# Image loads in halves of 64 partitions on two queues, and the first pack on the second

## The chip, the cores and the metric

The kernel runs on one core of a Trainium2 chip. The metric is device microseconds for one execution. Five engines with queues of their own work side by side: TensorE (PE in the profile; its weight loads are PEld), VectorE (DVE), ScalarE (ACT), GpSimd (POOL) and SyncE (SP). They meet only at semaphores. Transfers between HBM and SBUF are issued by an engine's queue and carried out by 16 DMA engines.

## The reference

A small vision tower for 16 images of 3 x 128 x 128. Patches of 16 x 16 pixels become 64 tokens of width 64 for each image; three blocks follow.

```python
patches = x.reshape(B, C, nH, P, nW, P).transpose(0, 2, 4, 1, 3, 5).reshape(B, nH * nW, C * P * P)
h = einsum('bnp,dp->bnd', patches, conv_w.reshape(D, -1)) + conv_b     # 768 pixels -> 64
h = layer_norm(h, ln_w, ln_b) + sinusoidal_pe
h = windowed_attention(ffn(h)) + h                                     # 8 heads, window 64
h = ffn(h) + h
h = layernorm(h + attention_with_cosine_bias(h))
h = layernorm(h + rope_attention_and_mixture_of_8_experts(h))          # top 2 of 8
```

The change touches only the loads ahead of the first product, the patch embedding.

## The kernel before, in words

All activations are [128, 512] in fp32: 16 images of 64 tokens and width 64, two images' rows stacked in the partitions, with columns split into two halves g of 256. The order of each engine's instructions is written out by hand, one block an engine, and every wait is a semaphore.

The image is laid out on the host as six pieces x[k] of 128 pixels (partitions) by 1088 columns: 1024 columns of pixels and, behind them, 64 columns of the convolution's weights. Each row of a piece is 4352 bytes, a piece is 544 KB. Constants and weights come in packs of 128 rows: pack A (identity, convolution bias, centring matrix, positions, norm weights; 162 KB), pack B (first feed-forward and attention; 455.5 KB), D (the experts' up weights, `up_w`), C (the later attention blocks) and E (the experts' down weights, `down_w`).

Before, SyncE issues everything in this order: the six pieces (L247), A (L248), B (L249), D (L250), C (L251), E (L252). Each transfer adds 16 to its own semaphore when it has landed. The store at the end waits on VectorE.

TensorE first runs seven products on a tile of zeros (`stay_awake`, L270) and then takes the pieces in order. For each, `conv_products` waits for `x_loaded{k}` and adds four products (L278) to two PSUM banks, one for each column half; one `stay_awake` product stands between pieces. With the last piece the sums of the two halves are complete. ScalarE (L670) adds the bias, a column of pack A, to the first half, and VectorE (L893) to the second. TensorE centres them with a matrix of pack A (L323); ScalarE squares, VectorE sums, and the norm follows (L877, L902). Pack B is wanted next, by a small product at L327. VectorE splits `up_w` into a high and a low part (L918, L921) while TensorE works on the first feed-forward, then takes the keys (L945).

ScalarE's block begins with a wait for constants that GpSimd writes, a dummy activation that brings the table for square roots (`bring_table`, L643), a wait for pack A, and a wait for the convolution.

Of the kernel before, what the change touches and what calls it, by code (L numbers as in the profile page):

```python
# [26 lines left out]
P = 128  # L27
# [4 lines left out]
HALF = 64  # L32
COLS = B * N * D // P
HC = COLS // 2
KCH = C * PATCH * PATCH // P
# [32 lines left out]
def width(pack):  # L68
    return sum(pack.values())
# [12 lines left out]
def build(nc, x, pack_a, pack_b, pack_c, pack_d, pack_e, out):  # L82
    with ExitStack() as ctx:
        def sb(name, shape, dt=F32):
            return ctx.enter_context(nc.sbuf_tensor(name, shape, dt))
# [3 lines left out]
        def sem(name):  # L89

            if name not in made:
                made[name] = ctx.enter_context(nc.semaphore(name))
            return made[name]
# [4 lines left out]
        A = sb("pack_a_sb", [P, width(PACK_A)])  # L98
# [10 lines left out]
        def b(name):  # L109
            return Bp[:, columns(PACK_B, name)]  # L110
# [11 lines left out]
        x_sb = shared_x[:, :].rearrange("q (k c) -> q k c", k=KCH)  # L122
# [121 lines left out]
        @block.sync  # L244
        def _(sp):
            for k in range(KCH):
                sp.dma_start(x_sb[:, k, :], x[k]).then_inc(sem(f"x_loaded{k}"), 16)  # L247
            sp.dma_start(A[:, :], pack_a).then_inc(sem("pack_a_loaded"), 16)  # L248
            sp.dma_start(Bp[:, :], pack_b).then_inc(sem("pack_b_loaded"), 16)  # L249
            sp.dma_start(up_w[:, :], pack_d).then_inc(sem("up_w_loaded"), 16)  # L250
            sp.dma_start(Cp[:, :], pack_c).then_inc(sem("pack_c_loaded"), 16)  # L251
            sp.dma_start(down_w[:, :], pack_e).then_inc(sem("down_w_loaded"), 16)  # L252
            for first, last, groups in ((0, 4, 1), (4, 8, 3)):
                sp.wait_ge(sem("out_normed"), groups)
                rows = out.rearrange("(t p) n d -> t (p n) d", p=2)[first:last].rearrange("t q d -> q t d")
                sp.dma_start(rows, out_sb[:, first:last]).then_inc(sem("stored"), 16)
            sp.wait_ge(sem("stored"), 32)
# [3 lines left out]
        def _(pe):  # L261
# [9 lines left out]

            def conv_products(k):

                pe.wait_ge(sem(f"x_loaded{k}"), 16)
                for g in range(2):
                    for s in range(2):
                        first = s * COLS + g * HC
                        m = mm(PS[HALF * s:HALF * s + HALF, 4 + g, 0:HC], x_sb[:, k, 2 * COLS:XW], x_sb[:, k, first:first + HC],  # L278
                               start=(k == 0), stop=(k == KCH - 1))
                    if k == KCH - 1:  # L280
                        m.then_inc(sem("conv_summed"), 1)
# [31 lines left out]
            for k in range(KCH):  # L313
                conv_products(k)
                if k < KCH - 1:
                    stay_awake(1, 7)
# [321 lines left out]
        def _(act):  # L638
            f = nc.scalar.activation

            def bring_table(func):

                f(table_use[:, :], const(1.0), func)  # L643
# [14 lines left out]
            def gelus(name, u_banks):  # L658
                for g in range(2):
                    act.wait_ge(sem(name + "_up"), g + 1)  # L660
                    for m in range(2):
                        f(hidden[:, m, :, g * HC:(g + 1) * HC],
                          PS[:, u_banks[g]:u_banks[g] + 2, m * HC:(m + 1) * HC],
                          ACT.Gelu_apprx_tanh, bias=b("ff1_b")[:, m:m + 1]).then_inc(sem(name + "_gelu"), 1)

            act.wait_ge(sem("consts_made"), 1)
            bring_table(ACT.Sqrt)
            act.wait_ge(sem("pack_a_loaded"), 16)
# [674 lines left out]
```

## Time and profile before

| | us |
|---|---|
| median of 3 runs | 142.74 (142.62 to 142.86) |
| the profiled execution | 142.61 |
| its span, from first to last instruction | 140.8 |
| TensorE busy | 128.7 (91%) |
| VectorE busy | 93.2 (66%) |
| ScalarE busy | 62.3 (44%) |
| GpSimd busy | 18.3 (13%) |
| moved by the load queue | 7.07 MB |

The times of the profile are microseconds from the start of the span. A busy share is a mean over all stages; TensorE's includes the idle products that fill its waits. The loads stand at the head of the span, and what they set is read from the first 20 us, not from the means. The page's chain lists what the last instruction waited for, followed back to the start; an issue's time to landing runs from the start of the issuing instruction to the last of the transfer's semaphore increments.

### The profile page before, as it was taken

The page shows a single profiled execution, that of the slowest core. Times are in us where ns is not written, and L with a number is a line of the kernel's source. Part 1 is how long each engine was busy: PE and PEld are TensorE (multiplying, and loading weights), DVE is VectorE, ACT ScalarE, POOL GpSimd, SP SyncE. Part 2 cuts the span into 40 slices and gives each one's busy share as a digit, 9 for nine tenths or more (in the row PEclk, how much of TensorE's full clock was granted, in tenths as well). Part 3 has the DMA queues.
Part 4 walks back from the last instruction along what each step waited for, and adds up shares of the span by engine and source line. Part 5 has one row for each costly group of instructions (what it writes and reads, how often), then busy time and mean ns, then how long its engine had stood idle before and what let it go on. Part 6 is the DMA issues. An engine that isn't in the chain of part 4 may idle for free.

```text
span 140.8 us, 2675 instructions
## 1 busy us (share of the span) xinstructions
PE 128.7 (91%) x1082; PEld 89.1 (63%) x1089; DVE 93.2 (66%) x212; ACT 62.3 (44%) x122; POOL 18.3 (13%) x27
## 2 busy tenths in 40 slices
PE   6988999899988899999999999899999999999940
PEld 2334557346546666774777874688888788888830
DVE  0001875986995375758885517668888889698893
ACT  4001877576433184457637467746666700000000
POOL 7200051000000000000220000008991000000000
PEclk9999999999999999999999999999999999999996
DMA  5999940000000000000000000000000000000001
GB/s 172 341 398 435 410 181 0 0 0 0 5 2 0 5 0 2 0 5 0 0 0 5 0 5 0 0 0 0 0 0 0 7 0 0 0 5 23 15 0 37
DMA packets 2651, 7.22 MB, mean 51 GB/s; under 512 B 1232, under 2 KB 1360, under 8 KB 2512
## 3 DMA queue, kind: packets, MB, share of 16 engines
q1 hardware_dynamic: 2640, 7.07, 13.1%
q8 instruction: 8, 0.13, 0.4%
q14 instruction: 3, 0.02, 0.1%
HBM read 6.80 MB, written 0.26 MB: 50 GB/s over the span
## 4 chain that ended last, share of the span: by engine, by line
PE 65%; DVE 20%; DMA 6%; ACT 3%; issue 3%; SPq 2%; ACTq 0%
PE PS L630 15%; PE PS L598 8%; PE PS L599 7%; DMA shared_x<-x_dram 6%; PE PS L300 3%; DVE shifted L975 3%; DVE top L973 3%; PE PS L502 3%; PE PS L289 3%; PE PS L484 3%; PE PS L382 2%; PE PS L525 2%; DVE s L1225 2%; SPq L247 2%; PE PS L360 1%
## 5 line engine op out<-in xcount | busy, mean ns | idle before, releaser
L630 PE MATMUL PS<-down_w,shared_h 128*64 128x64 f32 (+1 forms) x246 | 24.7, 265 | 0.0
L630 PEld LDWEIGHTS PS<-down_w,shared_h 128*64 128x64 f32 (+1 forms) x246 | 20.1, 160 | 4.9 <-issue 0.4
L1169 DVE TENSOR_TENSOR shared_h<-PS,shared_f 128x512 f32<-128x512 f32 x22 | 15.1, 690 | 4.7 <-ACT shared_f L796 4.1
L598 PE MATMUL PS<-xf,up_hi 128*128 128x512 f32 x44 | 17.6, 401 | 0.5 <-DVE xf L1108 0.5
L599 PE MATMUL PS<-xf,up_lo 128*128 128x512 f32 x44 | 17.5, 397 | 0.0
L796 ACT ACTIVATE shared_f<-PS 128x512 f32<-128x512 f32 x22 | 13.2, 600 | 8.3 <-PE PS L599 8.3
L270 PE MATMUL PS<-idle_bf 128*128 128x512 bf16 x46 | 13.6, 418 | 1.8 <-POOL idle_bf L809 1.3
L853 POOL TENSOR_TENSOR r_exp<-euler,r_shift 128x64 f32<-128x64 f32 x1 | 10.6, 10589 | 23.7 <-DVE r_shift L1181 23.7
L803 ACT ACTIVATE std<-sq_sums,consts 128x2 f32<-128x2 f32 (+1 forms) x3 | 0.9, 296 | 24.5 <-DVE sq_sums L1201 24.5
L270 PEld LDWEIGHTS PS<-idle_bf 128*128 128x128 bf16 x53 | 5.1, 104 | 8.8 <-issue 4.3
L643 ACT ACT_TABLE_LOAD x8 | 10.3, 1283 | 0.8 <-PEq L1334 0.7
L973 DVE TENSOR_REDUCE top<-PS 128x8 f32<-128x512 f32 x12 | 8.3, 688 | 3.2 <-PE PS L502 1.7
L598 PEld LDWEIGHTS PS<-xf,up_hi 128*128 128x128 f32 x44 | 8.3, 189 | 2.6 <-DVE xf L1108 0.8
L599 PEld LDWEIGHTS PS<-xf,up_lo 128*128 128x128 f32 x44 | 8.3, 189 | 1.9
L713 ACT ACTIVATE probs<-PS 128x512 f32<-128x512 f32 x8 | 4.8, 597 | 10.2 <-PE PS L369 10.2
L893 DVE TENSOR_SCALAR kf<-PS,pack_a_sb 128x256 f32<-128x256 f32 x1 | 0.5, 484 | 13.3 <-PE PS L278 13.3
L360 PE MATMUL PS<-shared_h,qf 64*64 64x512 f32 x32 | 8.4, 610 | 0.4 <-DVE shared_h L950 0.4
L1225 DVE TENSOR_REDUCE s<-shared_p 128x64 f32<-128x512 f32 (+1 forms) x9 | 8.4, 938 | 0.3
L975 DVE TENSOR_TENSOR shifted<-PS,top 128x512 f32<-128x512 f32 x12 | 8.3, 692 | 0.4
L369 PEld LDWEIGHTS PS<-pack_a_sb,shifted 128*128 128x128 f32 x32 | 3.3, 140 | 7.4 <-DVE shifted L975 6.6
L849 POOL TENSOR_TENSOR qf<-shared_f 128x256 f32<-128x256 f32 x2 | 1.5, 726 | 48.8 <-DVE shared_f L1071 48.8
L278 PE MATMUL PS<-shared_x 128*64 128x256 f32 x48 | 6.8, 405 | 0.8 <-DMA shared_x<-x_dram 0.8
(176 smaller groups left out, 205.3 us busy)
## 6 DMA issues: line engine op xcount, KB each, us to landing
shared_x<-x_dram SPq DMA_DIRECT2D x6, 544.0 KB, 6.7
up_w<-pack_d_dram SPq DMA_DIRECT2D x1, 1408.0 KB, 11.8
pack_c_sb<-pack_c_dram SPq DMA_DIRECT2D x1, 779.5 KB, 12.9
down_w<-pack_e_dram SPq DMA_DIRECT2D x1, 576.0 KB, 13.8
pack_b_sb<-pack_b_dram SPq DMA_DIRECT2D x1, 455.5 KB, 9.3
out_dram<-k SPq DMA_DIRECT2D x2, 128.0 KB, 2.0
pack_a_sb<-pack_a_dram SPq DMA_DIRECT2D x1, 162.0 KB, 8.7
```

What stands on the lines that cost most here:

```text
L270: mm(PS[:, bank, 0:cols], idle_bf[:, 0:P], idle_bf[:, 0:cols], start=True, stop=True)
L360: t = mm(PS[r, 6 + w % 2, :], qf[r, w * N:(w + 1) * N], k_heads[r, w].rearrange("q h n -> q (h n)"), start=True, stop=True)
L598: mm(PS[:, UP_BANKS[n % UPBUF] + v, :], up_hi[:, at:at + P], xf[:, s, :], start=True, stop=False)
L599: t = mm(PS[:, UP_BANKS[n % UPBUF] + v, :], up_lo[:, at:at + P], xf[:, s, :], start=False, stop=True)
L630: t = mm(PS[r, LAST_BANK if last_half else bank, ex[0] * D:(ex[-1] + 1) * D], hh[:, ch, s, u * P + r.start:u * P + r.stop], down_w[:, firs ...
L643: f(table_use[:, :], const(1.0), func)
L796: f(gate[:, n % UPBUF, :], PS[:, UP_BANKS[n % UPBUF], :], ACT.Silu).then_inc(sem("gated"), 1)
L853: g_.tensor_tensor(small["exp"][:, :, :], euler[:, :, :], small["shift"][:, :, :], ALU.pow).then_inc(sem("router_exp"), 1)
L973: v.reduce_max(tops, rows, AX).then_inc(sem(name + "_top"), 1)
L975: v.tensor_tensor(shifted[:, n % 2, :].rearrange("q (b h n) -> q b h n", b=2, n=N), rows, tops.unsqueeze(3).to_broadcast([P, 2, 4, N]), AL ...
L1169: v.tensor_tensor(hh[:, ch, s, :], PS[:, UP_BANKS[n % UPBUF] + 1, :], gate[:, n % UPBUF, :], ALU.mult)\
L1225: v.reduce_sum(mixed[:, u, s, :], w.rearrange("q e d -> q d e"), AX).then_inc(sem("tile_mixed"), 1)
```

## The change

Each image piece is loaded by two transfers of 64 partitions. SyncE issues the lower halves, ScalarE the upper halves, at the head of its block and ahead of the wait for constants. Both add 16 to the piece's semaphore, and TensorE waits for 32. Pack A is issued by ScalarE after its six halves. SyncE goes on with B, D, C and E as before.

```diff
         @block.sync
             for k in range(KCH):
-                sp.dma_start(x_sb[:, k, :], x[k]).then_inc(sem(f"x_loaded{k}"), 16)
-            sp.dma_start(A[:, :], pack_a).then_inc(sem("pack_a_loaded"), 16)
+                sp.dma_start(x_sb[0:HALF, k, :], x[k, 0:HALF]).then_inc(sem(f"x_loaded{k}"), 16)
             sp.dma_start(Bp[:, :], pack_b).then_inc(sem("pack_b_loaded"), 16)
...
             def conv_products(k):
-                pe.wait_ge(sem(f"x_loaded{k}"), 16)
+                pe.wait_ge(sem(f"x_loaded{k}"), 32)
...
+            for k in range(KCH):
+                act.dma_start(x_sb[HALF:P, k, :], x[k, HALF:P]).then_inc(sem(f"x_loaded{k}"), 16)
+            act.dma_start(A[:, :], pack_a).then_inc(sem("pack_a_loaded"), 16)
             act.wait_ge(sem("consts_made"), 1)
             bring_table(ACT.Sqrt)
```

## Rows read from the trace of the kernel before

**Rows 1.** The page: the chain that ended last, by engine and by line.
```profile
PE 65%; DVE 20%; DMA 6%; ACT 3%; issue 3%; SPq 2%; ACTq 0%
```

**Rows 2.** The chain in order of time, around the image: start us, us, what.
```profile
3.19 8.82 DMA shared_x<-x_dram
...
12.05 0.68 PE PS L278 x4
...
12.81 0.48 ACT kf L670
...
13.43 1.14 PE PS L323 x8
```

**Rows 3.** Timeline of SyncE's queue: start us, us, engine line operation, tiles, count.
```profile
0.73 2.97 SPq L247 DMA_DIRECT2D shared_x<-x_dram  x6
3.74 0.50 SPq L248 DMA_DIRECT2D pack_a_sb<-pack_a_dram  x1
4.28 0.85 SPq L249 DMA_DIRECT2D pack_b_sb<-pack_b_dram  x1
...
6.00 0.44 SPq L251 DMA_DIRECT2D pack_c_sb<-pack_c_dram  x1
```

**Rows 4.** Stretches: us, busy time by engine, TensorE clock, DMA share, GB/s.
```profile
2.25:4.75 2.50, 2.50 (x8) 0.78 (x8) 0.00 (x0) 0.00 (x0) 2.13 (x8) 1.00 1.02 404
4.75:6.00 1.25, 1.25 (x9) 0.43 (x5) 0.00 (x0) 0.00 (x0) 0.00 (x0) 1.00 0.82 247
6.00:8.00 2.00, 1.47 (x12) 0.64 (x12) 0.00 (x0) 0.00 (x0) 0.00 (x0) 1.00 0.99 363
8.00:12.00 4.00, 3.75 (x26) 1.68 (x27) 0.00 (x0) 0.00 (x0) 0.00 (x0) 1.00 1.02 410
```

**Rows 5.** DMA issues: sixth piece alone, then packs; KB each, us to landing.
```profile
shared_x<-x_dram SPq DMA_DIRECT2D x1, 544.0 KB, 8.8
...
up_w<-pack_d_dram SPq DMA_DIRECT2D x1, 1408.0 KB, 11.8
...
pack_b_sb<-pack_b_dram SPq DMA_DIRECT2D x1, 455.5 KB, 9.3
...
pack_a_sb<-pack_a_dram SPq DMA_DIRECT2D x1, 162.0 KB, 8.7
```

**Rows 6.** Timeline of TensorE's products; in brackets idle time before and its releaser.
```profile
3.41 1.06 PE L270 MATMUL PS<-idle_bf 128*128 128x512 bf16 x2
4.40 1.35 PE L278 MATMUL PS<-shared_x 128*64 128x256 f32 x8
...
6.00 1.08 PE L278 MATMUL PS<-shared_x 128*64 128x256 f32 x8
...
7.94 1.08 PE L278 MATMUL PS<-shared_x 128*64 128x256 f32 x8 [0.53 <-DMA shared_x<-x_dram]
...
9.32 1.08 PE L278 MATMUL PS<-shared_x 128*64 128x256 f32 x8
...
10.66 1.08 PE L278 MATMUL PS<-shared_x 128*64 128x256 f32 x8
...
14.40 0.28 PE L327 MATMUL PS<-pack_b_sb 128*128 128x1 f32 x2
```

**Rows 7.** Timeline of ScalarE and VectorE around the loads.
```profile
0.72 1.28 ACT L643 ACT_TABLE_LOAD   x1 [0.72 <-PEq L1334]
...
12.81 0.47 ACT L670 ACTIVATE kf<-PS,pack_a_sb 128x256 f32<-128x256 f32 x1 [10.59 <-PE PS L278]
13.27 0.48 DVE L893 TENSOR_SCALAR kf<-PS,pack_a_sb 128x256 f32<-128x256 f32 x1 [13.27 <-PE PS L278]
...
17.47 0.94 DVE L918 TENSOR_SCALAR up_hi<-up_w,pack_a_sb 128x1408 fp32r<-128x1408 f32 x1
...
22.64 0.48 DVE L945 TENSOR_SCALAR kf<-PS,pack_b_sb 128x256 f32<-128x256 f32 x1 [2.51 <-PE PS L346]
```

**Rows 8.** The page: packets of all queues, by size.
```profile
DMA packets 2651, 7.22 MB, mean 51 GB/s; under 512 B 1232, under 2 KB 1360, under 8 KB 2512
```

## The prediction

> **What bounds the kernel now.** I read the page's chain first. It puts 65% of the span on TensorE and 20% on VectorE, and 6% on one transfer of the image [rows 1]. So the loads matter in one place only, and the chain in order of time says which: from 3.19 us the kernel waits 8.82 us for the sixth image piece. At 12.05 TensorE multiplies it, at 12.81 ScalarE reads the first half of the sum with the bias out of pack A, at 13.43 TensorE centres it [rows 2]. From there to the store no transfer stands on the chain, so a microsecond won or lost before L670 or L323 is a microsecond of the kernel. What must be judged is when piece six and pack A land, and whether TensorE could use an earlier landing.
>
> The second view is SyncE's own queue: six image issues in 2.97 us, pack A at 3.74, pack B at 4.28 [rows 3]. A piece costs about 0.5 us to issue (2.97 / 6). Moving it costs more: 544 KB are 557,056 bytes, at the 410 GB/s of the stretch from 8 to 12 us that is 1.36 us [rows 4]. The queue is therefore always ahead of the engines that move the bytes: the sixth piece is issued at 3.19 and lands 8.8 us later [rows 5]. Issue time is not the bound, the bytes are.
>
> The third view is the rate by stretch: 404 GB/s from 2.25, a sag to 247 from 4.75 to 6.00, 363 to 8.00, then 410 [rows 4]. Against 407 throughout, the sag loses 1.25 x 160 + 2.00 x 44 = 0.29 MB, or 0.7 us. It begins while SyncE issues pack B (0.85 us, the longest of the rows shown) [rows 3]; the trace does not say what causes it.
>
> The fourth view is TensorE's timeline. It fills with idle products to 4.47 (3.41 + 1.06), takes piece one at 4.40, piece two at 6.00, waits for piece three until 7.94, and then needs 1.34 us for a piece with its idle product (9.32 to 10.66) [rows 6]. With every piece there in time the six would start at 4.40, 6.00, 7.34, 8.68, 10.02 and 11.36. So no landing, however early, is worth more than 12.05 - 11.36 = 0.69 us; an earlier first piece is worth nothing, since the idle products fill TensorE until then.
>
> **The change part by part.**
>
> *The halves on SyncE.* Six issues of 64 rows take the place of six of 128. Between 0 (half the rows, yet a fixed cost) and half of 2.97 us is saved on SyncE, plus 0.54 us for pack A (3.74 to 4.28) [rows 3]. None of it is on the path: what follows (B, D, C, E) goes onto a queue that is full. Worth 0.
>
> *The halves and pack A on ScalarE.* Seven issues of about 0.5 us (0.43 to 0.85 by SyncE's rows) are 3.5 us at the head of ScalarE, 6 us at most. Behind them stand the table load of 1.28 us, which now starts at 0.72, and then nothing until L670: ScalarE sat idle 10.59 us before it [rows 7]. 6 + 1.5 us end well before 12.8. Cost 0; without that cover it would be 3.5 us.
>
> *The bytes of the image.* The same bytes move, in turn from two queues; if each DMA engine gets the share it had, piece six lands when all 3.34 MB have moved, as before. The bounds: sooner by the 0.7 us of the sag, if that belonged to one queue holding everything; later by 1.05 us, if the halves move at 363 GB/s (worked out under the rivals). The nearest row is the same bytes in the same kernel, 12.01 [rows 2]. I take a landing 0 to 0.2 us sooner, 0.1.
>
> *Pack A beside pack B.* This is the step that decides. Before, A stood directly behind piece six and ahead of B on one queue: it landed at 3.74 + 8.7 = 12.44, 0.43 after piece six, and B at 4.28 + 9.3 = 13.58, 1.14 after A [rows 3, 5]. So A was there 0.3 us before ScalarE was ready to use it (12.76, the product's end and the wait). After, SyncE's queue goes on to B as soon as its last half is out, while ScalarE's goes on to A; the two run side by side. Both have 128 rows, one packet each: the packets under 2 KB less those under 512 B are 1360 - 1232 = 128, A's [rows 8]. If the engines alternate by packet, A is done only when B nearly is: 0.43 + 1.14 = 1.57 us after piece six, less one packet of B (128 rows on 16 engines are 8 each, 1.14 / 8 = 0.14), say 1.43. If they alternate by bytes, after 2 x 0.43 = 0.86. If A goes first, 0.43. From piece six at 11.91 that puts A at 13.34, 12.77 or 12.34, and L670 at 13.4, 12.81 or 12.71. The first costs 13.4 - 12.81 = 0.6 us, the others 0 and -0.1. VectorE's half (L893) waits for A too, but was at 13.27 [rows 7] and moves by 0.15 only; the centring of the first half (L323) waits for L670 and moves by the full 0.6, and the second half stands behind it on TensorE. I take 0.6: the packets are alike in number, and no row shows a queue that is preferred.
>
> By the Trainium skill ("DMA: Bandwidth & Descriptors", Queues, rings and completion order) each engine goes round the queues that have work, a packet at a time. By that A is held, and the sum is +0.6; by a share in bytes it would be 0. No row before the change has two busy load queues, so nothing here tests it.
>
> *B, D, C, E.* The total is unchanged, and B lands with A. TensorE wants B at 14.40 [rows 6], 0.8 us after it lands. D lands at 16.97 and VectorE wants it at 17.47; should it be late, VectorE has 2.51 us of idle time before L945 [rows 7]. Cost 0.
>
> *The wait for 32.* The products of a piece wait for both halves, so for the later one. With two queues in step that is a packet, below 0.1 us, inside the landing above.
>
> Sum: +0.6 for A, in which the 0.1 of the image is already counted, and 0 for the rest, on the profiled run of 142.61 (span 140.8): 143.2. The median of the three runs stands 0.13 above that run, so 143.3 as a median.
>
> **The rivals.**
>
> *The sag goes (not slower).* If the 0.7 us of the sag came from one queue holding everything, piece six lands at 11.3, TensorE takes it at its bound of 11.36, and A, by packets, lands at 11.3 + 1.43 = 12.73, so L670 starts at 12.8 as before: 142.7 as a median. If A gets its turn by bytes it lands at 12.16 and L670 starts at 12.2, 0.6 us sooner: 142.1. Between them 142.4. For it: the sag starts when the queue is long. Against it: it also coincides with the issues of B and what follows, which remain.
>
> *A is not held (not slower, or faster).* If A keeps its 0.43 us behind piece six, the start of L670 follows the products alone: 142.6 with the sag, 142.0 without (0.69 us, TensorE's bound). For it: A is small. Against it: B's rows are in the other queue since about 4 us.
>
> *The halves move slower (slower).* A transfer of 128 rows is replaced by two of 64, whose rows may fall on the engines otherwise. If the whole image moved at the 363 GB/s of the stretch from 6 to 8 us instead of 410, 3.34 MB would take 9.2 us instead of 8.15, +1.05, and with A held +1.65: 144.4; at the 247 of the worst stretch, 5.4 us more. It decides as soon as the loss passes TensorE's wait for data. Beside it I weigh a rule of the Trainium skill ("DMA: Bandwidth & Descriptors", Rules for kernel authors): two transfers to disjoint partition halves are not worth it, since both use all 16 engines. By that alone the landing does not move, as in my forecast.
>
> *ScalarE's half does not start with SyncE's.* ScalarE's table load started at 0.72, as the engine's first instruction [rows 7]. Were it still put first, ScalarE's halves would lag 1.28 us, SyncE's queue would finish its halves early, and B's 1.14 us would go ahead of the last ScalarE halves: +1.1, 143.9. The issues come first in the text of the kernel, so I think it unlikely.
>
> **How the numbers follow.** Forecast, A held and the image as before: 143.3, its own range 143.0 to 143.5, chance 0.34. Sag gone: 142.1 to 142.7, chance 0.22. A not held: 142.0 to 142.7, chance 0.20. Halves slower: 144.4 and more, chance 0.18. ScalarE late: 143.9, chance 0.06. The low end is TensorE's bound, 142.74 - 0.69 = 142.05, so 142.0; the high end takes in the slower halves to 144.8 and leaves about one in ten above. A difference of 0.2% (0.29 us) is about what can be told from none. Faster: 0.13 of the sag case and 0.14 of the case of A not held, 0.27. Same: 0.08 and 0.06 of these, 0.06 of the forecast and 0.01 of the slower halves, 0.21. Slower: the rest, 0.52.
>
> **What would show it.** Right: the profile has a second load queue with ScalarE issues from 0.7 to about 4 us, the table load behind them; TensorE's sixth product at 11.9 to 12.1; pack A landing within 0.2 us of pack B; the wait before L670 on ScalarE ending with pack A's transfer rather than with TensorE, at about 13.4; everything after shifted by the same amount. Wrong: the sixth product near 11.4 (the sag was the queue's), A landing 0.4 us after the image (short loads pass), or products two to six each later than before (slower halves).

## The result, and the profile after

The changed kernel is slower: 147.19, 147.42 and 148.69 us against a median of 142.80, a ratio of 1.035 (95% interval 1.028 to 1.042). Every ratio here leaves out the executions that came out slow as a whole: one of the changed kernel's four (150.22 us), two of ten with whole pieces on two queues, and six of twelve with pack A alone on ScalarE. The forecast was 143.3, in a range of 142.0 to 144.8: the sign was right, the size far off. The profiled execution is the one of 148.69 us, with a span of 146.9, so the profile shows more than the loss of the other two (4.4 and 4.6 us).

The page's chain by engine, and the chain in order of time (start us, us, what), beside [rows 1, 2]:

```profile
PE 62%; DVE 19%; DMA 10%; ACT 3%; issue 3%; ACTq 3%
...
4.81 14.03 DMA pack_a_sb<-pack_a_dram
18.86 0.48 ACT kf L672
19.48 1.14 PE PS L322 x8
```

The transfer on the chain is now pack A, not the image. L670 (L672 in the changed kernel) starts at 18.86 instead of 12.81, 6.05 us later, and from there to the end of the span nothing changed: 146.9 - 18.86 = 128.0 against 140.8 - 12.81 = 128.0. The whole loss of 6.08 us between the two profiled runs lies before that instruction. TensorE's timeline splits it, beside [rows 6]:

```profile
5.75 1.08 PE L277 MATMUL PS<-shared_x 128*64 128x256 f32 x8 [1.42 <-DMA shared_x<-x_dram]
...
8.33 1.98 PE L277 MATMUL PS<-shared_x 128*64 128x256 f32 x8 [1.17 <-DMA shared_x<-x_dram]
...
10.77 1.98 PE L277 MATMUL PS<-shared_x 128*64 128x256 f32 x8
...
13.22 1.59 PE L277 MATMUL PS<-shared_x 128*64 128x256 f32 x8
...
15.06 1.08 PE L277 MATMUL PS<-shared_x 128*64 128x256 f32 x8
...
16.40 1.08 PE L277 MATMUL PS<-shared_x 128*64 128x256 f32 x8 [0.25 <-DMA shared_x<-x_dram]
```

The sixth product starts at 16.40 instead of 12.05: 4.35 us, all but some 0.2 of it for the image, as the landings below show. From there to L672 pass 2.46 us instead of 0.76: 1.70 us for pack A. The stretches, to be read against [rows 4] (us, busy time by engine, TensorE clock, DMA share, GB/s):

```profile
2.25:4.75 2.50, 2.08 (x6) 0.49 (x4) 0.00 (x0) 0.00 (x0) 2.14 (x8) 1.00 1.00 251
4.75:6.00 1.25, 0.25 (x2) 0.20 (x4) 0.00 (x0) 0.56 (x1) 0.00 (x0) 1.00 1.04 230
6.00:8.00 2.00, 1.15 (x9) 0.38 (x5) 0.00 (x0) 0.92 (x2) 0.00 (x0) 0.86 1.03 246
8.00:12.00 4.00, 3.67 (x15) 1.64 (x17) 0.00 (x0) 0.00 (x0) 0.00 (x0) 0.50 1.01 282
...
2.25:16.00 13.75, 11.15 (x50) 4.15 (x48) 0.00 (x0) 1.49 (x2) 2.14 (x8) 0.75 1.01 266
```

This is the main reading. The DMA share is 1.00 to 1.04 as before, so the DMA engines are no less busy, but they move 230 to 282 GB/s where they moved 404 and 410. The time is in the transfers themselves, not in waiting for issues. TensorE's granted clock falls to its lower level (0.86 on the mean of the third stretch, 0.50 in the fourth) during the second of its waits for pieces (1.42 and 1.17 us), and products there take 1.98 us instead of 1.08; the last two take 1.08 again. (The shown clock is not the whole of it: in the run with pack A back on SyncE, below, two pieces' products take 1.98 us as well, at a granted clock of 1.00.)

The queues, beside [rows 3, 7] (start us, us, engine, line), and the landings, beside [rows 5]:

```profile
0.73 3.74 SPq L247 DMA_DIRECT2D shared_x<-x_dram  x6
0.73 4.04 ACTq L666 DMA_DIRECT2D shared_x<-x_dram  x6
...
4.81 0.60 ACTq L667 DMA_DIRECT2D pack_a_sb<-pack_a_dram  x1
...
5.44 1.28 ACT L642 ACT_TABLE_LOAD   x1 [5.44 <-issue]
...
18.86 0.47 ACT L672 ACTIVATE kf<-PS,pack_a_sb 128x256 f32<-128x256 f32 x1 [11.92 <-DMA pack_a_sb<-pack_a_dram]
```
```profile
up_w<-pack_d_dram SPq DMA_DIRECT2D x1, 1408.0 KB, 15.6
...
pack_b_sb<-pack_b_dram SPq DMA_DIRECT2D x1, 455.5 KB, 12.9
...
pack_a_sb<-pack_a_dram ACTq DMA_DIRECT2D x1, 162.0 KB, 14.0
...
shared_x<-x_dram SPq DMA_DIRECT2D x1, 272.0 KB, 11.8
shared_x<-x_dram ACTq DMA_DIRECT2D x1, 272.0 KB, 12.0
```

The last two lines are the halves of the sixth piece, issued at 3.87 and 4.15: they landed at 15.7 and 16.15, 4.14 us later than the whole piece before (12.01). TensorE, behind after its long products, took the piece 0.25 us after that; it cost the kernel nothing here, since pack A came later still. Both queues start at 0.73; ScalarE's table load moved behind its issues and is hidden, as forecast. Pack B landed at 4.51 + 12.9 = 17.4, pack A only at 18.8.

### The profile page after: what moved, and what is told of

It is laid out like the page before. It is cut to its first block, busy times and chain, and to the rows that moved or that the text cites. A ratio compares the mean times of both kernels' runs of the same rounds, so it can differ in the third digit from the quotient of the medians.

```text
span 146.9 us, 2681 instructions
## 1 busy us (share of the span) xinstructions
PE 131.0 (89%) x1082; PEld 89.7 (61%) x1089; DVE 93.5 (64%) x212; ACT 62.3 (42%) x122; POOL 19.5 (13%) x27
## 4 chain that ended last, share of the span: by engine, by line
PE 62%; DVE 19%; DMA 10%; ACT 3%; issue 3%; ACTq 3%
PE PS L629 15%; DMA pack_a_sb<-pack_a_dram 10%; PE PS L597 7%; PE PS L598 7%; PE PS L299 3%; DVE shifted L977 3%; DVE top L975 3%; PE PS L501 3%; ACTq L666 3%; PE PS L288 3%; PE PS L483 3%; PE PS L381 2%; PE PS L524 2%; DVE s L1227 2%; PE PS L359 1%
## 5 line engine op out<-in xcount | busy, mean ns | idle before, releaser
L277 PE MATMUL PS<-shared_x 128*64 128x256 f32 x48 | 8.8, 502 | 2.8 <-DMA shared_x<-x_dram 2.8
## 6 DMA issues: line engine op xcount, KB each, us to landing
pack_b_sb<-pack_b_dram SPq DMA_DIRECT2D x1, 455.5 KB, 12.9
out_dram<-k SPq DMA_DIRECT2D x2, 128.0 KB, 2.0
```

## The experiments

Theory 1: rows of one half of the partitions are slower to write than rows of both halves, and that is the 4.35 us. Theory 2: two busy queues are slower than one. Theory 3: smaller transfers are slower. For pack A: it is held by what the other queue moves. Where an experiment has a ratio, it is to the kernel before.

### Four shapes on one quiet queue

```diff
+            sp.wait_ge(sem("up_split"), 1 + len(UP_STEPS))
...
+            places = [probe[:, 0], probe[:, 1], up_w[:, 0:XW], up_w[:, XW:2 * XW]]
+            for cuts in (((0, P),), ((0, HALF), (HALF, P)), ((0, HALF),), ((32, 96),)):
+                for k in range(4):
+                    for r0, r1 in cuts:
+                        sp.dma_start(places[k][r0:r1], x[k, r0:r1]).then_inc(sem("probed"), 16)
+                        done += 16
+                sp.wait_ge(sem("probed"), done)
```

> The kernel before, with extra transfers of the first four image pieces into spare space, issued by SyncE alone after the experts' up weights are split, when no other load runs. Four batches, each waited for: whole pieces of 128 rows; the same in halves 0 to 63 and 64 to 127 in turn; only rows 0 to 63; only rows 32 to 95. Theory 1 (the half is the cause: the rows of one half of the partitions are worse to write than rows of both): 405 GB/s for the whole pieces, 250 to 300 for the halves in turn, about 205 for 0 to 63 alone, and about 405 again for 32 to 95, which has rows of both halves. Theory 2 (two busy queues are the cause): about 405 in all four batches, since one queue issues all. Theory 3 (smaller transfers are the cause): 405 for the whole pieces and 250 to 300 for all the others, 32 to 95 among them.

Stretches inside the four batches, in their order (last column GB/s):

```profile
44.50:49.00 4.50, 3.89 (x64) 3.20 (x66) 1.45 (x4) 0.98 (x2) 0.00 (x0) 1.00 1.01 406
53.00:61.00 8.00, 8.00 (x77) 5.85 (x76) 5.06 (x11) 4.17 (x8) 0.00 (x0) 1.00 1.03 231
65.00:69.00 4.00, 3.87 (x19) 2.71 (x18) 3.10 (x12) 3.00 (x7) 0.00 (x0) 1.00 0.94 202
72.75:74.75 2.00, 2.00 (x25) 1.70 (x19) 1.82 (x3) 0.72 (x3) 0.00 (x0) 1.00 0.94 311
```

Whole pieces run at 406. Rows 0 to 63 alone run at 202, half of that. The same rows followed in turn by 64 to 127 are hardly faster, 231, less than the 250 to 300 that was expected: what seems to matter is what the engines write at one moment, and on one queue they mostly work in the same half. Theory 2 falls: a single queue issued all four. Rows 32 to 95 come to 311, less than the 405 of theory 1 but well above theory 3's equality with 0 to 63. Here each transfer had 272 KB and took about 0.6 us to issue, which feeds the engines about 460 GB/s at most, so the batch may have been short of work; hence the next probe.

### Which 64 rows

```diff
+            sp.wait_ge(sem("up_split"), 1 + len(UP_STEPS))
...
+            places = [probe[:, :, :], up_w[:, 0:2 * XW].rearrange("q (k c) -> q k c", k=2)]
+            for r0 in (0, HALF, 32, 16):
+                rows = slice(r0, r0 + HALF)
+                for n in range(2):
+                    sp.dma_start(places[n][rows], x[2 * n:2 * n + 2, rows].rearrange("k q c -> q k c")).then_inc(sem("probed"), 16)
...
+                sp.wait_ge(sem("probed"), done)
```

> The kernel before with four batches of extra transfers by SyncE when no other load runs, each batch two transfers of 544 KB (64 rows of two pieces), so that issuing takes less of the time than in the first probe, where rows 32 to 95 came to 311 GB/s. Rows 0 to 63, 64 to 127, 32 to 95, 16 to 79, in that order. If the cause is that 64 rows of one half of the partitions share too few ways into the memory (theory 1): about 205 GB/s for 0 to 63 and for 64 to 127, 380 or more for 32 to 95, and between them, 230 to 320, for 16 to 79, which has 48 rows of one half and 16 of the other. If any 64 rows are slow and the first probe's 311 was a part of that: 200 to 310 for all four alike. If only a start at row 0 or 64 is slow: 380 or more for both 32 to 95 and 16 to 79.

Stretches inside the batches for rows 0 to 63, 64 to 127, 32 to 95 and 16 to 79:

```profile
45.50:49.50 4.00, 3.68 (x65) 2.79 (x64) 1.18 (x3) 1.11 (x3) 0.00 (x0) 1.00 1.03 207
53.50:57.50 4.00, 4.00 (x35) 2.63 (x33) 1.89 (x4) 2.22 (x4) 0.00 (x0) 1.00 1.05 228
61.50:63.50 2.00, 2.00 (x33) 1.22 (x28) 1.41 (x6) 0.71 (x3) 0.00 (x0) 1.00 1.02 418
67.50:71.50 4.00, 4.00 (x32) 3.00 (x30) 3.60 (x10) 2.70 (x6) 0.93 (x2) 1.00 0.95 190
```

64 rows move at 418 GB/s when they are 32 to 95, and at 207 and 228 when they are one half. Same count of rows, same row size, same size of transfer, same queue, same source tensor: theory 3 falls, and theory 1 stands. Rows 16 to 79 were to lie between and did not (190); having some rows in each half isn't enough.

The Trainium skill ("SBUF — State Buffer", Door 1: The DMA port swizzle) says that writes enter SBUF through 16 ports, that rows 0 to 63 reach only eight of them, and that rows 32 further on share the port of the first. The first three batches agree with it: half the rate for each half, all of it for 32 to 95. For 16 to 79 its table gives twelve ports, so a mere count of ports would have them faster than a half. But by the same table four of the twelve get eight of the rows each (16 to 31 and 48 to 63), as many as every port gets of rows 0 to 63; if the fullest port sets the time, they are as slow as a half. That fits the 190 beside 207; it is an argument, and no run here tests it apart.

### Both halves by SyncE

```diff
+                sp.dma_start(x_sb[HALF:P, k, :], x[k, HALF:P]).then_inc(sem(f"x_loaded{k}"), 16)
+            sp.dma_start(A[:, :], pack_a).then_inc(sem("pack_a_loaded"), 16)
...
-            for k in range(KCH):
-                act.dma_start(x_sb[HALF:P, k, :], x[k, HALF:P]).then_inc(sem(f"x_loaded{k}"), 16)
-            act.dma_start(A[:, :], pack_a).then_inc(sem("pack_a_loaded"), 16)
```

> The changed kernel with both halves and pack A issued by SyncE, A ahead of B as before: the halves without the second queue. Theories 1 and 3: the image moves at 250 to 280 GB/s as in the changed kernel, the sixth product starts at about 16.4 us, A lands 0.4 us behind the image and holds nothing, L670 starts at 17.2: +4.4 on before, about 147.2. Theory 2: the image moves at about 405 GB/s, sixth product at about 12.0, 142.8.

148.37 us, ratio 1.040 (1.038 to 1.043): more than forecast. The sixth product, ScalarE's first read, and a stretch of the image:

```profile
17.62 1.08 PE L279 MATMUL PS<-shared_x 128*64 128x256 f32 x8 [1.03 <-DMA shared_x<-x_dram]
...
18.38 0.47 ACT L671 ACTIVATE kf<-PS,pack_a_sb 128x256 f32<-128x256 f32 x1 [16.16 <-PE PS L279]
...
8.00:12.00 4.00, 3.64 (x17) 1.54 (x17) 0.00 (x0) 0.00 (x0) 0.00 (x0) 0.57 1.03 236
```

One queue moves the halves at 236, two queues at 246 to 282 [the stretches above]. The halves cost it, and the second queue wins a little of it back, presumably because the two halves are then written at once for part of the time. L671 started at 18.38, as soon as the products let it: with A on the same queue ahead of B, nothing held it.

### Pack A back on SyncE

```diff
+            sp.dma_start(A[:, :], pack_a).then_inc(sem("pack_a_loaded"), 16)
             sp.dma_start(Bp[:, :], pack_b).then_inc(sem("pack_b_loaded"), 16)
...
-            act.dma_start(A[:, :], pack_a).then_inc(sem("pack_a_loaded"), 16)
```

> The changed kernel with pack A back on SyncE, between its last image half and pack B. The image moves as in the changed kernel, sixth product at about 16.4. If A was held by B and D from the other queue, A now lands within 0.8 us of the image, L670 follows the products at about 17.2, and the time is 1.0 to 1.7 us below the changed kernel. If A was late for another reason, L670 stays at 18 to 19 us and the time does not move.

146.79 us, ratio 1.029 (1.026 to 1.032). Sixth product and ScalarE's first read:

```profile
16.24 1.08 PE L278 MATMUL PS<-shared_x 128*64 128x256 f32 x8 [0.94 <-DMA shared_x<-x_dram]
...
17.01 0.47 ACT L672 ACTIVATE kf<-PS,pack_a_sb 128x256 f32<-128x256 f32 x1 [10.68 <-PE PS L278]
```

The image is as late as in the changed kernel (16.24 against 16.40), but ScalarE is released by TensorE again, 0.77 us after the sixth product starts, and the 1.70 us are gone from the trace. In time, the changed kernel's three runs stand 0.4, 0.6 and 1.9 us above this median; by the ratios it is 0.6%, 0.8 us, and their intervals overlap. That pack A was held is shown by the trace, at 1.70 us in the execution profiled; what it costs in a typical run is not settled, and may be no more than the 0.6 us of the forecast.

### Whole pieces on two queues

```diff
-            for k in range(KCH):
+            for k in range(0, KCH, 2):
                 sp.dma_start(x_sb[:, k, :], x[k]).then_inc(sem(f"x_loaded{k}"), 16)
...
+            for k in range(1, KCH, 2):
+                act.dma_start(x_sb[:, k, :], x[k]).then_inc(sem(f"x_loaded{k}"), 16)
```

> The kernel before with whole pieces of 128 rows, the first, third and fifth issued by SyncE and the others by ScalarE; packs by SyncE. Two queues without the halves. Theories 1 and 3: the rate stays near 405 GB/s, the sixth product starts at 12.0 to 12.6 (pack A shares the last piece's time), 142.6 to 143.4. Theory 2: 250 to 280 GB/s, sixth product at about 16, 146.5 to 147.5.

142.84 to 144.26 us, ratio 1.006 (1.002 to 1.009): 0.8 us, at the upper end of what theories 1 and 3 allowed. Stretches, then products:

```profile
4.75:6.00 1.25, 0.27 (x2) 0.20 (x4) 0.00 (x0) 0.00 (x0) 0.00 (x0) 1.00 1.02 418
6.00:8.00 2.00, 2.00 (x17) 0.86 (x13) 0.00 (x0) 0.00 (x0) 0.00 (x0) 1.00 1.03 422
...
5.74 1.08 PE L278 MATMUL PS<-shared_x 128*64 128x256 f32 x8 [1.26 <-DMA shared_x<-x_dram]
...
12.53 1.08 PE L278 MATMUL PS<-shared_x 128*64 128x256 f32 x8 [0.25 <-issue]
```

Two queues do not lower the rate: 418 and 422, and the sag of [rows 4] is absent. Theory 2 falls a second time. The small loss is of another kind. The first two pieces land almost together (5.7 and 5.9 us), so the first product starts at 5.74 instead of 4.40, and at 1.34 us a piece TensorE takes the sixth at 12.53, though it landed at 11.3 (issued on ScalarE at 1.64, 9.7 us to landing).

### The same without idle products

```diff
             for k in range(KCH):
                 conv_products(k)
-                if k < KCH - 1:
-                    stay_awake(1, 7)
```

> Whole pieces on two queues as in the run before, without the idle product between pieces. There the sixth piece landed at 11.35 us, but TensorE, starting at 5.74 and needing 1.34 us for a piece with its idle product, took it at 12.53 only. Without the idle products a piece takes 1.08 us and the sixth product starts as the piece lands, at 11.3 to 11.5: 0.5 to 0.7 us below before, 142.0 to 142.3. If the waits without idle products lower TensorE's granted clock, products take 1.98 us as in the changed kernel and the sixth starts at 12.5 or later, 143 or more.

142.64 us, ratio 1.000 (0.998 to 1.002): no gain. The last two pieces' products are one row:

```profile
11.15 1.95 PE L278 MATMUL PS<-shared_x 128*64 128x256 f32 x16 [0.80 <-DMA shared_x<-x_dram]
```

The clock held, and TensorE did wait for the data until 11.15, but the pieces of two queues land in pairs: two pieces' products (1.95 us) remain after the last landing, one piece's (1.08) before. They end at 13.10, where the kernel before ends its products at 12.05 + 1.08 = 13.13. What the rate won, the pairing gave back.

### Halves by columns

```diff
+                sp.dma_start(x_sb[:, k, 0:XW // 2], x[k, :, 0:XW // 2]).then_inc(sem(f"x_loaded{k}"), 16)
+            sp.dma_start(A[:, :], pack_a).then_inc(sem("pack_a_loaded"), 16)
...
+                act.dma_start(x_sb[:, k, XW // 2:XW], x[k, :, XW // 2:XW]).then_inc(sem(f"x_loaded{k}"), 16)
```

> The changed kernel with the pieces halved by columns: SyncE issues columns 0 to 543 of all 128 rows, ScalarE columns 544 to 1087; pack A by SyncE ahead of B. As many transfers of the same size on the same two queues as in the changed kernel, but each over all 128 partitions. Theory 1 (rows of one half of the partitions are what is slow): 380 GB/s or more, sixth product at 11.5 to 12.6, 142.2 to 143.3. Theory 3 (small transfers or small packets are what is slow): 250 to 300 GB/s, sixth product near 16, 146 to 147.5.

142.81 us, ratio 1.000 (0.999 to 1.002). Two stretches, and the sixth product:

```profile
6.00:8.00 2.00, 2.00 (x12) 0.71 (x10) 0.00 (x0) 0.00 (x0) 0.00 (x0) 1.00 1.03 385
8.00:12.00 4.00, 3.74 (x25) 1.65 (x26) 0.00 (x0) 0.00 (x0) 0.00 (x0) 1.00 1.05 402
...
12.71 1.08 PE L278 MATMUL PS<-shared_x 128*64 128x256 f32 x8 [0.25 <-DMA shared_x<-x_dram]
```

Twelve transfers of 272 KB on two queues, rows half as long, and the rate is 385 to 402, against 246 to 282 for the halves by rows. The sixth product, at 12.71, is 0.1 us past what was expected and 3.7 us ahead of the changed kernel's. Cut along the other axis, the split costs nothing, and gains nothing.

### Packs B, D, C and E issued later

```diff
             sp.dma_start(A[:, :], pack_a).then_inc(sem("pack_a_loaded"), 16)
+            sp.wait_ge(sem("x_loaded3"), 16)
```

> The kernel before with SyncE waiting for the fourth image piece before it issues packs B, D, C and E. If their issue is what makes the rate sag between 4.75 and 8 us, the image comes at about 405 GB/s throughout, the sixth product starts at 11.3 to 11.5 and the time is 0.4 to 0.7 us below before. If the sag has another cause, the sixth product stays at about 12.0 and the time within 0.2 us of before.

142.57 us, ratio 1.000 (0.998 to 1.001). A stretch and the sixth product:

```profile
4.75:6.00 1.25, 1.25 (x11) 0.55 (x9) 0.00 (x0) 0.00 (x0) 0.00 (x0) 1.00 0.94 362
...
11.89 1.08 PE L279 MATMUL PS<-shared_x 128*64 128x256 f32 x8 [0.30 <-DMA shared_x<-x_dram]
```

The rate still sags, though to 362 GB/s and not to 247, and the sixth product starts only 0.16 us earlier. One execution of each does not tell whether that is the packs' issue: the two probes load their image and packs as the kernel before does, and in them the same stretch shows 334 and 296. The cause of the sag stays open, and it is worth little.

### Pack A alone on ScalarE

```diff
-            sp.dma_start(A[:, :], pack_a).then_inc(sem("pack_a_loaded"), 16)
...
+            act.dma_start(A[:, :], pack_a).then_inc(sem("pack_a_loaded"), 16)
             act.wait_ge(sem("consts_made"), 1)
```

> The kernel before with pack A alone moved to ScalarE, at the head of its block: the second part of the change without the halves. ScalarE issues it at 0.7 us, so it goes round by packets with the first image piece: it lands at 3.5 to 4.5 us, the first piece 0.4 us later than before, and so every later one; sixth product at 12.2 to 12.5, +0.1 to +0.4 us. If a queue were served by bytes or a later queue had to wait, A would land with the second or a later piece and the sixth product would not move.

Ratio 0.999 (0.997 to 1.001): the forecast loss did not show. The execution profiled (144.42 us) is not one that this ratio rests on, and I read no cause from it. In the runs compared, moving pack A to ScalarE shows no cost as such; in the changed kernel it stands there behind the image and beside B and D.

## Why the prediction was wrong, step by step

*What bounds the kernel:* right. The whole difference lies before L670, and nothing behind it moved.

*Issues and the table load cost nothing:* right. SyncE's six issues did not get shorter with half the rows, though; they took 3.74 us instead of 2.97, outside the stated saving of 0 to half.

*The bytes of the image:* this is the step that failed. I took a landing 0.1 us sooner, on the ground that the same bytes move. They do, but at 266 GB/s over the stretch from 2.25 to 16 us, and piece six landed 4.14 us later. The plain sum, 3.34 MB in 12.6 us at that rate against 8.15 at 410, gives 4.4 us more; that it comes so close is partly luck, since before the image did not move at 410 throughout (375 GB/s from 2.25 to 11.5 us), and the stretch after carries 3.66 MB, so some of the packs too. The text had named the rival, "halves move slower", and the condition that "rows may fall on the engines otherwise". The condition was not the one that held: the engines stayed as busy as before (share 1.00 to 1.04), and what slowed the rows was the half of the partitions that they went to. And it priced the rival by the wrong row: the 363 GB/s of a mild stretch (+1.05), with the 247 GB/s of the worst one (+5.4) set aside as an extreme, and gave it a chance of 0.18. The right price lay between those two ends and close to the worse one. No row of before has a transfer that writes one half of the partitions, so there was no ground for choosing the milder row, and the range should have kept both ends. The rule of the Trainium skill that I weighed ("DMA: Bandwidth & Descriptors", Rules for kernel authors, against two transfers to disjoint halves) I took as "no gain"; the runs show a loss of about a third of the rate. The Trainium skill ("SBUF — State Buffer", Door 1: The DMA port swizzle), quoted above, would have warned of a loss: by it each half reaches only half of the ports.

*Pack A beside pack B:* the mechanism was right, the size too small for the run that was profiled. Forecast: A within 0.2 us of B, 0.6 us lost. Measured there: A 1.4 us after B, 1.70 us lost; the two other runs stand only 0.4 and 0.6 us above the run with pack A back on SyncE. By the sum, A shared the engines with B alone. In fact SyncE's queue ran ahead (its last image half landed at 15.7, ScalarE's at 16.15) and was through with B at 17.4, so A's last rows went beside the rows of D, which are 11,264 bytes long against B's 3,644: from 16.9 to 19 us the first queue still moved 79 packets, 0.89 MB, and the second its last 11. If turns go by packet, a short row waits for a long one, so the neighbour's row size sets the delay. That fits these rows and the landings; no run changes the neighbour alone to test it.

*The wait for 32:* no separate cost is seen.

*TensorE's bound of 0.69 us:* not reached by any run. The run without idle products shows what it left out: it counted landings one by one, and two queues deliver in pairs.

## What to carry to other kernels

Cut a load so that every transfer covers both halves of the partitions evenly; if two queues are to share a tile, cut it by columns or give each queue whole tiles. Before a transfer is split, compare the moving time of a piece (1.36 us here) with its issue time (0.5 us): where the first is longer, a second queue has nothing to save. A small load that others wait for belongs ahead of the large ones on one queue, not on a second queue beside them; and where a term has no row of its own kind, keep the worst row of the trace in the range.

## What the hardware showed that I had not expected

A DMA share of 1.0 says nothing of the rate: in one probe it was 1.03 at 207 GB/s and 1.02 at 418. Two transfers that together cover all partitions do not restore the rate when they are in flight at once: 246 to 282 GB/s on two queues, 231 in turn on one. Rows 16 to 79, 48 of one half and 16 of the other, were as slow as one half (190 GB/s), while 32 to 95 ran at 418. And an issue of 64 rows is no cheaper than one of 128: 0.62 us (3.74 / 6) against 0.50.
